# A graph kernel that streams its matrix as 0/1 marks in column groups of 7, 7 and 2, with a lower-part compare loaded by ScalarE

### What does this kernel compute?

```python
N, D, H, DH = 2048, 512, 16, 32
# adj: a symmetric 0/1 pattern with ones on the diagonal, times d_i * d_j (d = degree ** -0.5)
a = (adj + adj.T) * 0.5 + eye(N)
deg = a.sum(axis=1)
dinv = where(deg > 0, deg ** -0.5, 0)
y = (adj @ (dinv[:, None] * a * dinv[None, :])) @ x
x1 = layernorm(x + y)

seq = (x1 @ W_seq).reshape(N, H, DH)
score = leaky_relu(score1(seq, a1)[:, :, None] + score2(seq, a2)[:, None, :], 0.2)
attn = softmax(score + (1 - adj) * -65500.0, axis=-1)
hidden = einsum('hij,jhd->ihd', attn, seq).reshape(N, D) @ W_out + b_out
out = layernorm(x1 + elu(hidden))
```

### Which lines change?

The marks are no longer the scaled mean of `adj` and `adj_t`. VectorE compares `adj` with a threshold, `split_at`, and writes 0 or 1; the roots of the diagonal are applied to `z` and to `y`. ScalarE takes the row sums. The entries of `adj_t` are compared with `adj` only in the lower part (columns 0 to 128(k+1) of block k), and the square check covers that part. The 14 column blocks that are not the core's own are summed in two groups of 7 over all 16 row blocks; the own 2 follow from `c_own`, marks kept from the stream. The second stage reads the same `c_own`, so that the own columns are not loaded again, and takes two products per block of `z` where it took three. The own rows of `adj` are loaded a second time in the middle of the stream, for the picking of the largest entries. The weights of the scores come from a product on TensorE with a transposed `w_seq` in place of GpSimd's products and VectorE's sums. The indirect fetch of the extra rows is issued before the branch. Loads of `adj_t` are issued by ScalarE behind its checks. SBUF is laid out anew. Here is the core of the diff (`GW` = 7, `RING` = 4, `XR` = 3, `PICK_AT` = 10, `OB` = `EB` = 2):

```diff
-        parts = [(0, range(0, GB)), (1, range(0, HB)), (0, range(GB, HB + GB)), (1, range(HB, NB))]
-        last_rows = range(HB + GB, NB)
+        groups = (range(OB, OB + GW), range(OB + GW, NB))
+        parts = [(0, range(0, 4)), (1, range(0, 8)), (0, range(4, 12)), (1, range(8, 16)), (0, range(12, 16))]
         units = [(half, k, i) for i, (half, ks) in enumerate(parts) for k in ks]
...
+            def load_a(k):
+                if place(k) >= RING:
+                    if k in (PICK_AT + RING - OB, PICK_AT + RING - OB + 1):
+                        sp.wait_ge(mask_ready, k - (PICK_AT + RING - OB) + 1)
+                    else:
+                        sp.wait_ge(scaled, k - RING + 1 if k < PICK_AT else k - OB + 1 if k < PICK_AT + OB else k - RING + 1)
+                sp.dma_start(a_of(k)[:], adj_b[k]).then_inc(a_in[place(k) % RING], 16)
...
+            def load_x(k):
+                if k >= XR:
+                    sp.wait_ge(v_ready, k - XR + 1)
+                sp.dma_start(x_tile[k % XR][:], x_b[k]).then_inc(x_in[k % XR], 16)
+
+            def load_own(b):
+                sp.wait_ge(scaled, PICK_AT + b - RING + 1)
+                sp.dma_start(a_ring[(PICK_AT + b) % RING][:], adj_b[b]).then_inc(a_in[(PICK_AT + b) % RING], 16)
...
-            for k in range(NB):
-                s = k % 3
-                if k >= 3:
-                    sp.wait_ge(summed, k - 1 if k >= 4 else 1)
-                sp.dma_start(rows_of(k)[:], adj_b[k]).then_inc(rows_in[s], 16)
-                if k >= 3:
-                    sp.wait_ge(checked, k - 2)
-                sp.dma_start(t_stage[s][:], adj_tb[k]).then_inc(rows_in[s], 16)
-                if k >= 4:
-                    sp.wait_ge(v_ready, k - 3)
-                sp.dma_start(x_tile[k % 4][:], x_b[k]).then_inc(x_in[k % 4], 16)
-                if k == WA_AT - 1:
-                    sp.dma_start(w_early[:], w_v).then_inc(w_in, 16)
-                    for vec, tile in zip((a1, a2), a_rows):
-                        sp.dma_start(tile[:], row_of(vec)).then_inc(a_in, 16)
-            sp.wait_ge(summed, NB)
-            sp.dma_start(own_cols[0][:], cols_b[0]).then_inc(cols_in[0], 16)
-            sp.wait_ge(checked, NB)
-            sp.dma_start(own_cols[1][:], cols_b[1]).then_inc(cols_in[1], 16)
-            sp.wait_ge(bank_done, HB * len(parts))
-            sp.dma_start(w_raw[:], w_v).then_inc(wx_in, 16)
+            for k in range(PICK_AT):
+                load_a(k)
+                load_x(k)
...
+            for b in range(OB):
+                load_own(b)
+            for k in range(PICK_AT, NB):
+                load_a(k)
+                load_x(k)
+            sp.wait_ge(v_ready, NB)
             for b in range(OB):
...
+            sp.wait_ge(col_done, OB)
+            sp.dma_start(w_raw[:], w_v).then_inc(wx_in, 16)
             sp.dma_start(wo_raw[:], wo_v).then_inc(wo_in, 16)
...
+            pool.wait_ge(list_ready, 1)
+            pool.wait_ge(checked, NB)
+            for e in range(EB):
+                fetch(e_rows[e][:], adj, e_get[:, e:e + 1], e_in[e])
+            pool.wait_ge(v_ready, NB)
+            for e in range(EB):
+                fetch(x_t[OB + e][:], x, e_get[:, e:e + 1], xe_in)
...
-                pool.wait_ge(list_ready, 1)
-                pool.wait_ge(clo_ready, 1)
-                fetch(e_rows[0][:], adj, e_get[:, 0:1], near.e_in[0])
-                pool.wait_ge(near.clo, 1)
-                fetch(e_rows[1][:], adj, e_get[:, 1:2], near.e_in[1])
-                pool.wait_ge(col_done, HB)
...
-            def lead_now(k):
-
-                act.wait_ge(scaled, 2 * k + 1)
+            def row_sum(k):
+                wait_a(act, place(k))
+                nc.scalar.activation(unread[:], a_of(k)[:], ACT.Copy, accum_out=row_sums[:, k:k + 1]).then_inc(summed, 1)
+
+            def load_t(k):
                 if k >= 2:
-                    unit_read(act, used_now(k - 2), k - 2)
-                nc.scalar.copy(now_hi[k % 2][:], t_stage[k % 3][:, half_cols(used_now(k))]).then_inc(now_ready, 1)
-
-            def lead_kept(k):
-                act.wait_ge(scaled, 2 * k + 2)
-                if k >= KEPT:
-                    unit_read(act, 1 - used_now(k - KEPT), k - KEPT)
-                nc.scalar.copy(kept[:, k % KEPT, :], t_stage[k % 3][:, half_cols(1 - used_now(k))]).then_inc(kept_ready, 1)
+                    act.wait_ge(checked, k - 1)
+                act.dma_start(t_ring[k % 2][:, 0:(k + 1) * P], adj_tb[k][:, 0:(k + 1) * P]).then_inc(t_in[k % 2], 16)
...
             def check(k):
 
-                t = t_stage[k % 3][:, k * P:N]
-                act.wait_ge(now_ready, k + 1)
-                act.wait_ge(kept_ready, k + 1)
+                t = t_ring[k % 2][:, 0:(k + 1) * P]
+                act.wait_ge(scaled, k + 1)
                 nc.scalar.activation(t, t, ACT.Square, scale=2.0, bias=minus_one[:]).then_inc(squared, 1)
                 act.wait_ge(squared, k + 1)
                 nc.scalar.activation(t, t, ACT.Square, bias=minus_one[:], accum_out=row_off[:, k:k + 1]).then_inc(checked, 1)
...
+            for k in range(1, NB):
+                row_sum(k)
+                if 3 <= k < PICK_AT or k >= PICK_AT + 3:
+                    check(k - 3)
+                    load_t(k - 1)
                 lead_v(k)
-                lead_kept(k)
-                if k == NB - 1:
-                    for j in range(NB - 2, NB):
-                        scale_held(j)
-                    act.wait_ge(cols_in[0], 16)
-                    act.wait_ge(checked, NB - 1)
-                    nc.scalar.copy(c_hi[0][:], own_cols[0][:]).then_inc(chi_ready, 1)
-                check(k)
-                if k == GB - 1:
+                if k == 4:
                     hold(0)
-                if k == HB - 1:
+                if k == PICK_AT - 1:
+                    check(k - 2)
+                    load_t(k)
                     hold(1)
-                    act.wait_ge(norm_turned, 1)
-                    nc.scalar.copy(norm_sq[:, H:2 * H], norm_bank).then_inc(norm_sum, 1)
-                    act.wait_ge(held_ready, 2 * HB)
-                if HB <= k < NB - 1:
-                    for j in range(2 * (k - HB), 2 * (k - HB) + 2):
-                        scale_held(j)
-            act.wait_ge(checked, NB)
-            for i in range(NB):
-                lead_z(i)
+                    check(k - 1)
+                    load_t(k + 1)
+                    check(k)
+                    load_t(k + 2)
+            check(NB - 3)
+            load_t(NB - 1)
+            check(NB - 2)
...
+            for n in range(4):
+                lead_z(n)
+            check(NB - 1)
+            for n in range(4, NB):
+                lead_z(n)
...
+            def mark_edges(k):
+
+                a, now = a_of(k), used_now(k)
+                wait_a(dve, place(k))
+                if k >= 2:
+                    unit_read(dve, used_now(k - 2), k - 2)
+                nc.vector.tensor_scalar(now_hi[k % 2][:], a[:, group_cols(now)], split_at[:], None, ALU.is_gt).then_inc(now_ready, 1)
+                if k >= KEPT:
+                    unit_read(dve, 1 - used_now(k - KEPT), k - KEPT)
+                nc.vector.tensor_scalar(kept[:, k % KEPT, :], a[:, group_cols(1 - now)], split_at[:], None, ALU.is_gt).then_inc(kept_ready, 1)
+                nc.vector.tensor_scalar(c_own[:, k, :], a[:, 0:OWN], split_at[:], None, ALU.is_gt).then_inc(own_ready, 1)
 
             def add_diag(k):
 
...
+                nc.vector.scalar_tensor_tensor(out=dst, in0=ident[:], scalar=rs_sq[:, k:k + 1], in1=src.bitcast(F32),
                                                op0=ALU.mult, op1=ALU.add).then_inc(diag_ready, 1)
 
+            def compare(k):
+
+                cols = slice(0, (k + 1) * P)
+                t = t_ring[k % 2][:, cols]
+                dve.wait_ge(t_in[k % 2], 16 * (k // 2 + 1))
+                nc.vector.scalar_tensor_tensor(out=t, in0=a_of(k)[:, cols], scalar=1.0, in1=t, op0=ALU.mult, op1=ALU.not_equal,
+                                               accum_out=unlike[:, k:k + 1]).then_inc(compared, 1)
+                if k == 0:
+                    dve.wait_ge(rs_kept, 2)
+                    dve.wait_ge(rs_taken, 2)
+                dve.wait_ge(compared, k + 1)
+                nc.vector.scalar_tensor_tensor(out=t, in0=a_of(k)[:, cols], scalar=rs[:, k:k + 1], in1=rs_row[:, cols],
+                                               op0=ALU.mult, op1=ALU.mult).then_inc(scaled, 1)
+
...
+                    nc.vector.tensor_tensor(held[block][:], acc[:, j, :], held[block][:], ALU.add).then_inc(a_summed, 1)
+
+            def rest_z(n):
+                j = z_order[n]
+                src = acc[:, 4 + j, :] if j < OB else held[j][:]
+                dve.wait_ge(zhi_ready, n + 1)
+                nc.vector.scalar_tensor_tensor(out=z_lo[j][:], in0=src, scalar=z_scale[:, j:j + 1], in1=z_hi[j][:].bitcast(F32),
```

(194 more changed lines are left out.)

688 lines of the change are left out of this document (346 added, 342 removed).

### Where does the old version spend its time?

How to read it: one execution, slowest core, us unless ns; L and a number is a source line. 1 busy time by engine, 2 the same in 40 slices (tenths; PEclk the granted TensorE clock), 3 DMA queues, 4 the chain that set the end, 5 groups by cost and what they waited for, 6 DMA issues and landing times.

```text
span 298.4 us, 3032 instructions; the slowest of 8 cores (288.8 to 298.4 us)
## 1 busy us (share of the span) xinstructions
PE 238.1 (80%) x1093; PEld 192.1 (64%) x1093; DVE 194.3 (65%) x311; ACT 134.8 (45%) x181; POOL 73.1 (24%) x66
## 2 busy tenths in 40 slices
PE   0756689956759998799969796996999999983960
PEld 0644567735538786588847574884888887873940
DVE  1597823777893699999997969581157753417252
ACT  0488893765545968638587321412022500300110
POOL 6031200666430222022235992043000000000000
PEclk9979699996777999799997979997999997998695
DMA  6999959997569089775252800318000000000002
GB/s 149 325 339 315 290 175 331 358 354 289 205 256 381 5 271 308 254 294 206 110 144 81 273 2 11 130 38 349 2 0 2 0 0 3 0 0 0 2 5 75
DMA packets 14246, 47.24 MB, mean 158 GB/s; under 512 B 1424, under 2 KB 5520, under 8 KB 9872
## 3 DMA queue, kind: packets, MB, share of 16 engines
q1 hardware_dynamic: 13776, 44.35, 43.8%
q0 software_dynamic: 448, 2.62, 2.3%
HBM read 46.44 MB, written 0.52 MB: 157 GB/s over the span
## 4 chain that ended last, share of the span: by engine, by line
PE 37%; DVE 27%; issue 11%; DMA 10%; POOL 9%; ACT 4%; SPq 0%; DVEq 0%; POOLq 0%; ACTq 0%
PE acc L1319 10%; PE acc L1265 8%; DVE t_stage L869 8%; DMA t_stage<-adj_t 7%; PE acc L1345 6%; POOL w_prod L518 4%; POOL dinv_s L511 4%; DVE t_stage L865 3%; DMA e_rows<-adj,e_get 3%; PE acc L1403 3%; DVE v_lo L771 3%; PE acc L1310 2%; PE acc L1371 2%; DVE top_idx L781 2%; DVE top_val L778 1%
## 5 line engine op out<-in xcount | busy, mean ns | idle before, releaser
L1265 PE MATMUL acc<-v_hi,now_hi 128*128 128x512 f32 x128 | 59.6, 466 | 29.4 <-DVE v_lo L771 29.4
L1265 PE MATMUL acc<-v_lo,now_hi 128*128 128x512 f32 x128 | 58.1, 454 | 0.0
L1265 PEld LDWEIGHTS acc<-v_hi,now_hi 128*128 128x128 f32 x128 | 29.3, 229 | 40.2 <-issue 33.5
L511 POOL TENSOR_TENSOR dinv_s<-deg,halves 128x1 f32<-128x1 f32 x16 | 24.2, 1515 | 110.1 <-DVE deg L880 110.1
L869 DVE SCALAR_TENSOR_TENSOR t_stage<-a_stage,t_stage 128x2048 f32<-128x2048 f32 x14 | 32.0, 2287 | 12.0 <-DMA t_stage<-adj_t 11.9
L865 DVE SCALAR_TENSOR_TENSOR t_stage<-t_stage,rs,rs_row 128x1024 f32<-128x1024 f32 x32 | 39.6, 1278 | 0.0
L1265 PE MATMUL acc<-v_hi,kept 128*128 128x512 f32 x96 | 37.7, 393 | 0.6 <-ACT held L605 0.3
L1265 PE MATMUL acc<-v_lo,kept 128*128 128x512 f32 x96 | 37.5, 390 | 0.0
L1265 PEld LDWEIGHTS acc<-v_lo,now_hi 128*128 128x128 f32 x128 | 29.3, 229 | 6.6
L577 ACT CAST now_hi<-t_stage 128x1024 fp32r<-128x1024 f32 x16 | 16.8, 1051 | 35.0 <-DVE t_stage L865 28.4
L1319 PE MATMUL acc<-z_hi,c_hi 128*128 128x512 f32 x64 | 25.9, 405 | 0.2 <-issue 0.2
(11 more groups left out here) (225 smaller groups left out, 428.9 us busy)
## 6 DMA issues: line engine op xcount, KB each, us to landing
t_stage<-adj_t SPq DMA_DIRECT2D x16, 1024.0 KB, 8.8
a_stage<-adj SPq DMA_DIRECT2D x14, 1024.0 KB, 6.1
x_tile<-x SPq DMA_DIRECT2D x16, 256.0 KB, 9.2
own_rows<-adj SPq DMA_DIRECT2D x2, 1024.0 KB, 9.9
own_cols<-adj_t SPq DMA_DIRECT2D x2, 1024.0 KB, 6.2
w_early<-w_seq SPq DMA_DIRECT2D x1, 1024.0 KB, 13.8
w_raw<-w_seq SPq DMA_DIRECT2D x1, 1024.0 KB, 7.7
wo_raw<-w_out SPq DMA_DIRECT2D x1, 1024.0 KB, 5.5
```

Of the source, the lines that this page charges most:

```text
L511: nc.gpsimd.tensor_tensor(dinv_s[:, one], deg[:, one], halves[:, 0:1], ALU.pow).then_inc(scale_ready, 1)
L1265: mm = nc.tensor.matmul(acc[:, j, :], rows[:, j * P:(j + 1) * P], v[:, k, :], start=(first and n == 0), stop=(last and n == 1))
```

### How fast was the old version?

| what | value |
|---|---|
| median time | 299.72 us |
| profiled execution: its own time / its span | 300.14 us / 298.4 us |
| spans of the 8 cores | 288.8 to 298.4 us |
| granted TensorE clock, mean over the span | 0.90 to 0.93 of full speed |
| busy, slowest core: PE, DVE, ACT, POOL | 238.1, 194.3, 134.8, 73.1 us |
| bytes moved by that core | 47.24 MB |
| chain that ended last, by engine | PE 37%, DVE 27%, issue 11%, DMA 10%, POOL 9%, ACT 4% |

### What was predicted before the run?

It took TensorE, busiest but waiting for v_lo, to bound the stream. 299.7 us less 27 us there and 15 us in the second stage gave 258 us, taken as 262 for lower clock and pick stall, range 248 to 280.

### Did it help?

Run time went down by 1.4%.

The changed kernel takes 296.5 us (median of 4 runs, 294.27 to 297.43) against 300.33 us before (median of 4): 0.986 of the time, with a 95% interval of 0.982 to 0.990. The gain of 1.4% is clear of noise, but under the 2% from which a kernel is called faster here. The forecast was 262 us.

What follows compares the result with a forecast made beforehand.

Steps and rivals of the forecast that it cites:

- The second stage was to begin at 158 us: Stream and sums of z: they would end near 158 us instead of 184.94 us, 27 us earlier.
- 128 us of products: Stream, TensorE: the 512 products kept by the change would take 128 us at 0.25 us each.
- 10 us of start: Start of the kernel: 10 us counted in the time before the second stage.
- 20 us of stalls: Stream: about 20 us, as picks fill VectorE and the two-slot ring ties adj_t's load to compare and check.
- What goes is the wait for adj_t ahead of the marks: Stream, ahead of the marks: the wait for adj_t (VectorE idle 12.0 us) goes, with 7.9 of its 16.8 MB.
- VectorE's work per block: Stream, each row block: marks 2.3 us plus two passes 2.4 us, against 4.8 us before, so hardly smaller.
- The strongest way to slower: Late stream: load behind check behind compare loops over 10 us per block; stage ends 190 us, total near 303; slower 0.07.
- The second stage: forecast about 15 us less: Second stage: 4 x 16 products at 0.237 us go, 15 us, and about half of the 8.41 us fetch.
- The late `w_seq`: Second stage: a late w_seq load would give back some 4 us of the saving.

### Why was the prediction wrong?

The forecast was 262 us, 13% faster, and the kernel takes 296.5 us, 1.4% faster. The main cause is what VectorE does in the stream between the things that TensorE waits for: two passes over the lower part of `adj_t`, the larger cost, and an order in which TensorE's next operand stands behind a wait for TensorE. TensorE, the engine that sets the pace there, is idle as long as before, 42.5 us against 41.5 us, only for other reasons. Each of the two costs is shown by taking it away:

- **VectorE's two passes over the lower part of `adj_t`** (the compare and the scaling for the check). With load, compare and check cut to 128 columns per block the kernel took 277.1 us, 19.4 us less; with compare and check cut but the load kept in full 280.1 us; with ScalarE's check alone cut 295.2 us, no difference from the changed kernel in ratio (0.987 and 0.986). The last two kernels differ only in VectorE's passes, and so these are worth 15 of the 19.4 us (295.2 - 280.1); about 3 us are loads (280.1 - 277.1).
- **A lock step that was not foreseen.** VectorE writes `v_lo` of block k-1, which TensorE needs next, behind the marks of block k, and these wait for TensorE to read block k-2 from one of two tiles. TensorE idles 2.72 us five times, and after four of these gaps it runs part of the block at the lower clock. With `v_lo` moved ahead of the marks the kernel took 285.5 us, 11.0 us less.

With both taken away the kernel took 262.7 us, and the second stage began at 157.6 us, where the forecast had put it (158 us). That it meets the forecast so closely is chance in part: this kernel leaves out work that the forecast had counted in, and its 158 us are made up of other terms (below).

Step by step:

1. **The second stage was to begin at 158 us; it began at 192.3 us.** This is the step that failed, and all of its parts fell short. The forecast added up 128 us of products (512 at 0.25 us), 10 us of start and 20 us of stalls. Measured: 138.4 us for the products (0.270 us each), 42.5 us of start and waits, and 11.0 us of other TensorE work, which the sum had left out without a reason (the heads' weights, counts, lists, the spreading of the roots; 6.9 us before the change). The excess is 34 us: 10, 12.5 and 11 us. The same sum for the kernel before would have warned: its 512 products took 136.6 us, 0.267 us each, its other work 6.9 us and its start and waits 41.5 us, together its 185 us. The price of a product hangs on the waits, as the clock falls in them: with both costs taken away the products took 125.7 us, 0.246 us each, with 12.7 us of other work and 19.5 us idle.
2. **"What goes is the wait for adj_t ahead of the marks".** It went: VectorE waits 1.9 us for `adj_t`, where it had waited 11.9 us. But the forecast took a removed wait for a gain without asking what comes last in its place. That is TensorE's own reading of the block before last: VectorE waits 36.7 us for it ahead of the marks, and holds up `v_lo` behind them.
3. **VectorE's work per block, forecast as hardly smaller.** The marks were mis-sized, 0.68 + 0.68 + 0.35 = 1.7 us for 2048 columns, not 2.3 us, and the two passes over `adj_t` take 2.6 us per block, 42.1 us in all, not 2.4 us; the conclusion nearly held (4.3 us against 4.8 before). That this work can hold up TensorE was read rightly, but it was priced at 20 us of stalls together with the picks, where the passes alone cost 15 us of the kernel's time and the lock step came on top.
4. **The strongest way to slower**, a loop of load, compare and check late in the stream, with the stage ending at 190 us and a total near 303 us. The stage did end near there, at 192.3 us, but of that loop VectorE's passes are what costs (15 us), not the loads (about 3 us); and the total of 303 us took nothing for the shorter second stage. Where the loads are issued matters far more than that they wait: on the queue of `adj` the kernel took 319.7 us, 23 us more than the changed kernel, as the loads of `adj` then wait behind the checks (113.4 us of waiting in that queue). So the kernel is slower than before with these loads on that queue, in the one order of them that was tried.
5. **The second stage: forecast about 15 us less, measured 11.7 us less** (113.5 to 101.8 us). 64 products fewer at 0.23 us are some 15 us; the indirect fetch is off the chain, and a load of `w_seq` of 7.25 us and its rounding of 1.91 us stand in its place:

```profile
192.36 7.25 DMA w_raw<-w_seq
199.64 1.91 ACT w_hi L707
```

The parts were named rightly. The late `w_seq` was put at 4 us and has 9.2 us in the chain, which is the likeliest place of the missing 3 us; no run took it away, so this stays open.

A gap costs more than its own length here. After four of the five gaps of 2.72 us the products start 0.43 us apart for a while and the 14 products of the block take 4.8 to 5.0 us; after the fifth they start 0.23 us apart from the first ones on and take 3.48 us. The Trainium skill, "TensorE: Matmul & The Clock Gate" (Part 1: The HAM clock gate), says that the throttled state is the default and activity releases it. The trace agrees in that the spacing comes back to 0.23 us within the block, while TensorE is at work. With both costs away TensorE's same work up to the second stage took 138.5 us at a granted clock of 0.95 instead of 149.5 us at 0.88.

### What carries over to other kernels?

When a wait is taken away, follow the program order of the engine behind it: an instruction that waits for a free buffer holds up everything written below it, also what the buffer's reader needs next. Put what the consumer lacks ahead of what waits for the consumer. Keep loads that wait for slow work off the queue of the loads that everything waits for. And price a stage by all of the busiest engine's work and by its measured time per product, not by the main products at their best rate; do the same sum first for the kernel that you have, where the answer is known.

### What did the runs show of the hardware?

VectorE's compare of one float32 tensor with a scalar takes 0.68 us for 896 columns in the changed kernel (the marks), where its compare of two float32 tensors takes 1.08 us for as many. The same two with other widths are 0.35 us for 256 columns and 2.01 us for 1792. Two of these rows:

```profile
L931 DVE TENSOR_SCALAR c_own<-a_ring,split_at 128x256 fp32r<-128x256 f32 x16 | 5.5, 346 | 0.0
...
L956 DVE SCALAR_TENSOR_TENSOR t_ring<-a_ring,t_ring 128x896 f32<-128x896 f32 x1 | 1.1, 1077 | 0.0
```

A further column costs 0.53 ns in the first ((683 - 346) / 640) and 1.04 ns in the second ((2008 - 1077) / 896). The Trainium skill, "VectorE: DVE Perf Modes" (Mode 2×_2P), states that an operation with one tensor in SBUF can read it through both ports and two-tensor operations cannot; the trace agrees, with half the time per column.

The same kind of compare, 1792 columns into bf16, took nearly twice as long (2.16 us) before the change as after it (1.15 us):

```profile
L815 DVE TENSOR_SCALAR own_mask<-own_rows,least x2: 2147/2160/2172, 165.8 to 167.9; 128x1792 bf16<-128x1792 f32 x2
```

```profile
L874 DVE TENSOR_SCALAR own_mask<-a_ring,least x2: 1147/1150/1153, 107.0 to 108.0; 128x1792 bf16<-128x1792 f32 x2
```

Before the change GpSimd was working on two-tensor subtractions at that time (164.5 to 171.2 us):

```profile
164.50 6.72 POOL L532 TENSOR_TENSOR z_lo<-held,z_hi 128x512 fp32r<-128x512 f32 x4
```

After it, GpSimd ran nothing during the compare. The Trainium skill, "GPSIMD Engine Reference" (1. Specifications), states that its SBUF interfaces are shared with VectorE, with contention where VectorE runs in a two-port mode; that fits, but no run took GpSimd's work away alone, and the tiles lie elsewhere too, so the cause is not shown.

The Trainium skill, "DMA: Bandwidth & Descriptors" (Issuing engines are not separate DMA queues), states that issuing from several engines saves only the time to initiate a transfer, which is usually small. The trace agrees on the initiation, mostly 0.33 to 0.50 us for a load of `adj` or `adj_t`. The choice of the engine was still worth 23 us here (296.5 us with the loads of `adj_t` issued by ScalarE, 319.7 us with them on the queue of `adj`), because the waits ahead of the issues are taken in order on one engine: 113.4 us of waiting for checks stood ahead of later loads of `adj` and `x`.
